# Register reads, transposes, mask order and a table split in the first expert layer of a token tower

**Profiler page.** How to read it: one execution, slowest core, us unless ns; L and a number is a source line. 1 busy time by engine, 2 the same in 40 slices (tenths; PEclk the granted TensorE clock), 3 DMA queues, 4 the chain that set the end, 5 groups by cost and what they waited for, 6 DMA issues and landing times. The chain is left out here.

```text
span 1999.4 us, 60846 instructions
## 1 busy us (share of the span) xinstructions
PE 1357.1 (68%) x22870; PEld 1094.0 (55%) x22870; DVE 1133.3 (57%) x3862; ACT 648.4 (32%) x2375; POOL 744.2 (37%) x1612
## 2 busy tenths in 40 slices
PE   0899622664537321999659968888888888888442
PEld 0566412321414221999626636888888888887331
DVE  4455581497346673777566854555555555554663
ACT  3555310552113300444235633222222222222221
POOL 5333313473220216455444643333333333333211
PEclk9999855797757655999867976555555555555565
DMA  3550003401300041899400000000000000000001
GB/s 63 141 215 1 1 0 112 128 21 56 98 8 0 0 169 51 256 321 327 146 0 1 2 1 1 0 0 0 0 0 0 0 0 0 0 0 0 0 1 43
DMA packets 98709, 108.12 MB, mean 54 GB/s; under 512 B 30637, under 2 KB 76274, under 8 KB 98562
## 3 DMA queue, kind: packets, MB, share of 16 engines
q1 hardware_dynamic: 79298, 91.29, 14.3%
q0 software_dynamic: 6656, 9.55, 1.6%
q10 hardware_dynamic: 12672, 6.29, 1.1%
HBM read 83.74 MB, written 27.53 MB: 56 GB/s over the span
## 5 line engine op out<-in xcount | busy, mean ns | idle before, releaser
L2381 POOL COPY r_states<-gs_h 128x16 f32 x256 | 54.3, 212 | 381.0 <-DVE gs_h L2352 381.0
L2284 PE MATMUL gs_r<-gs_h,r_wh 128*128 128x8 bf16 x2048 | 97.7, 174 | 84.1 <-DVE gs_h L2352 84.1
L2370 POOL TENSOR_TENSOR gs_now<-gs_now 128x48 f32<-128x48 f32 x516 | 136.9, 265 | 20.2
L2312 ACT ACTIVATE gs_r<-gs_r 128x16 f32<-128x16 f32 x256 | 46.9, 183 | 276.7 <-PE gs_r L2284 276.7
L2352 DVE TENSOR_TENSOR_SCAN gs_h<-gs_weigh,gs_feed 128x48 f32<-128x48 f32 x256 | 65.8, 257 | 123.0 <-ACT gs_feed L2317 123.0
L2284 PEld LDWEIGHTS gs_r<-gs_h,r_wh 128*128 128x128 f16 x2048 | 74.7, 105 | 107.3 <-DVE gs_h L2352 107.3
L2345 DVE TENSOR_TENSOR gs_rh<-gs_r,gs_h 128x16 f32<-128x16 f32 x256 | 46.3, 181 | 150.3 <-ACT gs_r L2312 150.3
L1602 POOL DMA_INDIRECT expert_rows<-e_yb,e_xb x96 | 96.2, 1002 | 93.6 <-DVE e_yb L1737 92.0
L2284 PE MATMUL gs_c<-gs_rleft,r_wh 128*128 128x8 bf16 x3072 | 118.0, 168 | 0.0
L2284 PE MATMUL gs_r<-gs_hleft,r_wh 128*128 128x8 bf16 x3072 | 118.0, 168 | 0.0
L2284 PE MATMUL gs_z<-gs_hleft,r_wh 128*128 128x8 bf16 x3072 | 117.9, 168 | 0.0
(11 more groups left out here) (547 smaller groups left out, 3714.6 us busy)
## 6 DMA issues: line engine op xcount, KB each, us to landing
f_w<-in_experts_W_dram SPq DMA_DIRECT2D x96, 512.0 KB, 5.2
tagged_in<-blank SPq DMA_DIRECT2D x12, 528.0 KB, 6.5
e_xb<-tagged_in SPq DMA_DIRECT2D x96, 66.0 KB, 4.6
ex_xb<-sorted_in SPq DMA_DIRECT2D x24, 256.0 KB, 5.2
sorted_out<-ex_yb ACTq DMA_DIRECT2D x16, 256.0 KB, 2.4
sorted_in<-zeros SPq DMA_DIRECT2D x6, 512.0 KB, 6.0
sorted_out<-ex_ylate ACTq DMA_DIRECT2D x8, 256.0 KB, 3.2
f_rows<-expert_rows SPq DMA_DIRECT2D x8, 256.0 KB, 5.2
```

Of the source, the lines that this page charges most:

```text
L2284: last = nc.tensor.matmul(bank[g][i][:, m * B:m * B + B], t.wh_parts[wpart][:, g, k, m * P:m * P + P], parts[hpart][:, k * B:k * B + B], s ...
L2312: nc.scalar.activation(r[:, i], bank[R][i][:], ACT.Sigmoid).then_inc(r_ready, 1)
L2370: g.tensor_tensor(now[k][:, slot].rearrange("p g w -> p (g w)"), full, full.bitcast(BF16)[:, 1:6 * W:2], ALU.subtract).then_inc(np_ready[k ...
L2381: g.tensor_copy(states[:, :, :, bass.ds(n, 1)].rearrange("p k b o -> p (k b o)"), h[:, (u + 1) % RH, :, 2]).then_inc(copied, 1)
```

**Old kernel.**

| what | us |
|---|---|
| time, median of 3 runs (1999.82 to 2001.9) | 2000.38 |
| the profiled execution: its time, its span | 2001.11, 1999.4 |
| busy in the span: PE, PEld, DVE, ACT, POOL | 1357.1, 1094.0, 1133.3, 648.4, 744.2 |
| embedding: last row gather issued from, to | 32.40, 33.40 |
| route: last row scatter issued from, to | 320.22, 321.19 |
| first product: TensorE's first transpose | 335.68 |
| second product: first load issued, TensorE's first transpose | 491.33, 503.25 |
| spline: first predicated copy, end of the last output | 382.90, 485.60 |
| spline: weights `Wu_T` asked for | 365.54 |

**Computes.**

```python
tile_scores = (in_sigs @ tile_sigs.T).reshape(N, C, TPC)
sc = jnp.take_along_axis(tile_scores, best_c[:, None, None], axis=1)[:, 0, :]
local_best = jnp.argmax(sc, axis=-1)
tidx = best_c * TPC + local_best
h = jnp.einsum('nd,nhd->nh', xf, Wd[tidx])
hn = jax.nn.sigmoid(h)
idx = jnp.clip((hn * GRID).astype(jnp.int32), 0, GRID - 1)
base = jnp.take_along_axis(spline_bases[tidx], idx[..., None], axis=-1)[..., 0]
slope = jnp.take_along_axis(spline_slopes[tidx], idx[..., None], axis=-1)[..., 0]
local_pos = hn * GRID - idx.astype(h.dtype)
hs = base + slope * local_pos
y = jnp.einsum('nh,ndh->nd', hs, Wu[tidx]) * scale[tidx][:, None]
return x + y.reshape(B, S, D)
```

**Patch.** The 32 register reads of overflow block numbers, and the transposes of the picks with their copies to bf16, go from `expert_product` and `spline` into `route`. In `spline` the first gather comes first on GpSimd, the weights for the second product are asked for once two pairs have been gathered, a small sigmoid runs ahead of the first real one, ScalarE makes low masks ahead of the second tile's high masks, and the remainder is made by three operations behind chunks 4, 5 and 6 instead of two behind chunk 1. `split_tables` works in two halves and its load is issued ahead of the early weights.

```diff
@@ embed
+            tables_sync(sp)
             start_weight_loads(nc, t, sp, EARLY, t.early_in)
             t.early_count = t.arrived_count
-            tables_sync(sp)
@@ route, tensor
+            if pickT is not None:
+                for g in range(4):
+                    for k in range(4):
+                        last = nc.tensor.transpose(flipped[g][0:E, P * k:P * k + P], picks[0][:, 4 * g + k], t.ident[:])
+                    last.then_inc(picks_turned, 1)
+                pe.wait_ge(ids_ready, 1)
+                t.late = []
+                for m in range(0, OVER, 8):
+                    t.late += list(nc.values_load_multi_w_load_instructions(t.block_expert[0:1, E + m:E + m + 8],
+                                                                            engines=[mybir.EngineType.PE], min_val=0, max_val=E - 1)[1])
@@ route, scalar
+                for g in range(4):
+                    act.wait_ge(picks_turned, g + 1)
+                    for up in range(2):
+                        nc.scalar.activation(pickT[E * up:E * up + E, 512 * g:512 * g + 512], flipped[g][0:E], ACT.Copy).then_inc(pickT_ready, 1)
@@ route, vector
-            link(v.tensor_copy(t.block_expert[:], ids[:]))
+            v.tensor_copy(t.block_expert[:], ids[:]).then_inc(ids_ready, 1)
+            dve.wait_ge(ids_ready, 1)
@@ expert_product, tensor
-            late = []
-            for m in range(0, OVER, 8):
-                late += list(nc.values_load_multi_w_load_instructions(t.block_expert[0:1, E + m:E + m + 8], engines=[mybir.EngineType.PE],
-                                                                      min_val=0, max_val=E - 1)[1])
@@ split_tables
     def vector(dve):
         v = nc.vector
         v.memset(t.tables_1[E:P].bitcast(F32), 0.0)
-        dve.wait_ge(opened, 1)
-        v.tensor_tensor(full[:], full[:], t.tables_2[0:E], ALU.subtract).then_inc(closed, 1)
-        dve.wait_ge(opened, 3)
-        v.tensor_tensor(full[:], full[:], t.tables_1[0:E], ALU.subtract).then_inc(closed, 1)
+        for i in range(2):
+            dve.wait_ge(first, i + 1)
+            v.tensor_tensor(part(full, i), part(full, i), part(t.tables_2[0:E], i), ALU.subtract).then_inc(closed, 1)
+        for i in range(2):
+            dve.wait_ge(second, 2 * i + 2)
+            v.tensor_tensor(part(full, i), part(full, i), part(t.tables_1[0:E], i), ALU.subtract).then_inc(closed, 1)
...
+        for i in range(2):
+            s.activation(part(t.tables_2[0:E], i), part(full, i), ACT.Copy).then_inc(first, 1)
+        for i in range(2):
+            act.wait_ge(closed, i + 1)
+            s.activation(part(t.tables_1[0:E], i), part(full, i), ACT.Copy).then_inc(second, 1)
+            s.activation(part(t.tables_2[E:P], i), part(full, i), ACT.Copy).then_inc(second, 1)
+        for i in range(2):
+            act.wait_ge(closed, i + 3)
+            s.activation(part(t.tables_1[0:E], i), part(full, i), ACT.Copy).then_inc(third, 1)
@@ spline, sync
+            for pair in range(2):
+                sp.wait_ge(gathered[pair], 32)
             sp.dma_start(t.tile_weights[:], t.inp["Wu_T"].rearrange("e h d -> h e d")).then_inc(up_in, 16)
@@ spline, scalar
-            for g in range(4):
-                act.wait_ge(turned, g + 1)
-                for up in range(2):
-                    nc.scalar.activation(pickT[E * up:E * up + E, 512 * g:512 * g + 512], bank(g)[0:E], ACT.Copy).then_inc(pickT_ready, 1)
             act.wait_ge(thresholds, 2)
+            nc.scalar.activation(settled[:], below[:, 0:1], ACT.Sigmoid)
             sigmoids(0)
             act.wait_ge(u_ready, 1)
             for pair in range(PAIRS):
-                for u in range(2):
-                    masks(2 * pair + u)
+                n = 2 * pair
+                high_masks(n)
+                low_masks(n)
+                low_masks(n + 1)
+                if pair == 0:
+                    open_cells(n)
+                    open_cells(n + 1)
+                high_masks(n + 1)
                 if pair + 1 < PAIRS:
                     sigmoids(pair + 1)
-                for u in range(2):
-                    n = 2 * pair + u
-                    act.wait_ge(expanded, 2 * CHUNKS * pair + u + 1)
-                    nc.scalar.activation(sel[:, n % SLOTS], tabs[u][:, 0], ACT.Copy).then_inc(opened, 1)
+                if pair:
+                    open_cells(n)
+                    open_cells(n + 1)
@@ spline, gpsimd
+            gather(0)
+            g.tensor_scalar(below[:], t.iota64[:, 0:G], -SMALL / G, None, ALU.mult).then_inc(thresholds, 1)
             g.tensor_scalar(short[:], t.iota64[:, 0:G], SMALL / G, None, ALU.mult).then_inc(thresholds, 1)
-            g.tensor_scalar(below[:], t.iota64[:, 0:G], -SMALL / G, None, ALU.mult).then_inc(thresholds, 1)
-            gather(0)
+            pick_tile(0)
+            pick_tile(1)
             gather(1)
@@ spline, vector
+            def steps(pair):
+                i = pair % 2
                 dve.wait_ge(gap_ready, pair + 1)
-                v.scalar_tensor_tensor(out=over[:, i], in0=gap[:, i], scalar=0.0, in1=gap[:, i],
-                                       op0=ALU.is_gt, op1=ALU.subtract).then_inc(over_ready, 1)
+                v.tensor_scalar(step[:, i], gap[:, i], 0.0, None, ALU.is_gt).then_inc(step_ready, 1)
+
+            def remainders(pair):
+                i = pair % 2
+                dve.wait_ge(step_ready, pair + 1)
+                v.tensor_tensor(over[:, i], step[:, i], gap[:, i], ALU.subtract).then_inc(over_ready, 1)
...
-                    if q == 1:
+                    if q == 4:
+                        gaps(pair)
+                    if q == 5:
+                        steps(pair)
+                    if q == 6:
                         remainders(pair)
```

More of the change, by code:

```diff
@@ L690, with route @@
 OVER = 32
-def route(nc, t, name, picks, scatter_first=None, rows=P):
+def route(nc, t, name, picks, scatter_first=None, rows=P, pickT=None):
     K = len(picks)
@@ L710, in route @@
         pc = ctx.enter_context(nc.psum_tensor(f"{name}_count", [P, E], F32))
-        merged, counted, ranked, chain_s, slot_ready = sem("merged"), sem("counted"), sem("ranked"), sem("chain"), sem("slot_ready")
+        merged, counted, ranked, chain_s, slot_ready, ids_ready = (
+            sem(n) for n in ("merged", "counted", "ranked", "chain", "slot_ready", "ids_ready"))
+        picks_turned, pickT_ready = sem("picks_turned"), sem("pickT_ready")
+        flipped = [ctx.enter_context(nc.psum_tensor(f"{name}_flipped{i}", [P, 512], F32)) for i in range(4)] if pickT is not None else None
         block = ctx.enter_context(nc.Block())
@@ L737, in _ @@
             last.then_inc(ranked, 1)
+            if pickT is not None:
[8 more added lines that the diff above has]
+                                                                            engines=[mybir.EngineType.PE], min_val=0, max_val=E - 1)[1])
+        if pickT is not None:
+            @block.scalar
+            def _(act):
+                for g in range(4):
+                    act.wait_ge(picks_turned, g + 1)
+                    for up in range(2):
+                        nc.scalar.activation(pickT[E * up:E * up + E, 512 * g:512 * g + 512], flipped[g][0:E], ACT.Copy).then_inc(pickT_ready, 1)
+                act.wait_ge(pickT_ready, 8)
         @block.vector
@@ L880, in multiply @@
                     else:
-                        w = weights[:, bass.ds(late[PER * (s - OWN) + n], 1)].rearrange("p o d -> p (o d)")
+                        w = weights[:, bass.ds(t.late[PER * (s - OWN) + n], 1)].rearrange("p o d -> p (o d)")
                         last = nc.tensor.matmul(plate[2 * (s % 2) + n // 4][0:HALF_ROWS, D * (n % 4):D * (n % 4) + D], x, w, start=True, stop=True)
                 last.then_inc(multiplied, 1)
-            late = []
-            for m in range(0, OVER, 8):
-                late += list(nc.values_load_multi_w_load_instructions(t.block_expert[0:1, E + m:E + m + 8], engines=[mybir.EngineType.PE],
-                                                                      min_val=0, max_val=E - 1)[1])
             if weights_there is not None:
@@ L1001, in split_tables @@
 def split_tables(nc, t, full):
-    tables_in, opened, closed = (t.sem("tables_" + n) for n in ("in", "opened", "closed"))
+    tables_in, first, second, third, closed = (t.sem("tables_" + n) for n in ("in", "first", "second", "third", "closed"))
+    part = lambda a, i: a[:, TABLE // 2 * i:TABLE // 2 * i + TABLE // 2]
     def sync(sp):
@@ L1018, in scalar, with spline @@
         act.wait_ge(tables_in, 16)
[L1019 to L1025, removed]
+        for i in range(2):
[7 more added lines that the diff above has]
+            s.activation(part(t.tables_1[0:E], i), part(full, i), ACT.Copy).then_inc(third, 1)
+        act.wait_ge(third, 2)
     return sync, vector, scalar
-def spline(nc, t, raw, out, pick, scattered, up_in):
+def spline(nc, t, raw, out, pickT, scattered, up_in):
     CHUNKS = G // 2
```

(47 more changed lines are left out.)

**Outcome.** The edit saved 1.7% of the run time.

The changed kernel takes 1966.55 us (median of 4 runs, 1965.75 to 1967.43) against 2000.1 us of the kernel before on the same chip: ratio 0.9833, 95% interval 0.9816 to 0.985. That is 33.6 us less; the spans of the two profiled executions differ by 33.8 us.

What follows compares the result with a forecast made beforehand. The prediction took one core's serial chain of stages, in its first 500 us, to pass savings to the end: 3.5 + 14 + 7.5 - 2.3 + 7.5 = 30 us, so 2000.4 becomes 1970 us, likely 1963 to 1980.

Steps and rivals of the forecast that it cites:

- the spline's start: Start of the spline: rows about 4.5 us earlier, table load's 1.28 us mostly hidden, one high-mask set off the path: 7.5 us saved.
- the products: Both expert products: TensorE's 12 us idle are 32 register reads; moved into routing, 7 us saved in each, 14 in all.
- the pairs: Spline pairs: remainder moved to chunk 4 and later misses GpSimd's long subtraction; 7 x 1.4 less 8 x 0.3, 7.5 us saved.
- the new wait: Spline: third pair's gather hangs on the second sigmoid, which moves less than VectorE; one stall, about 2.3 us lost.
- the embedding: Table split: earlier load and overlapping halves shorten the chain; then row gathers bind, perhaps held up by four subtractions: 3.5 us saved.
- The case for a slower end: Products, gathers, pairs: 12 us are loads' own time, later weights delay gathers, remainder meets GpSimd; 2006 us; slower: chance 0.02.

**Why the prediction was right, and where its terms were off.**

It forecast 1970 us, between 1963 and 1980, by five terms; measured were 1966.55 us. Four of the five had the right sign and mechanism with a size that was off, and one, the spline's start, credited a gain to parts that do not bring it. The sum came close in part by luck: against the marks of the two traces the products gave 3.4 us more than forecast, the pairs 1.4 more and the new wait cost 0.9 less, while the embedding and the spline's start gave 1.2 and 1.1 less.

**The main cause: register reads ahead of both products.** Each product began with TensorE reading 32 overflow block numbers into registers. It stood idle for 12.25 and 11.88 us after its first row load was asked for, with no releaser in the profile. With these reads alone moved into routing, where TensorE waits for scatters anyway, the first transpose came 2.99 and 2.83 us after the load, and the kernel took 1981.67 us instead of 2001.43: 19.8 of the 33.6 us. Routing grew by nothing (23.84 us from its first scatter to the first load before, 23.82 with the reads in it). The prediction named this rightly, and sized it at 14 us, because it let TensorE then wait about 5 us for a load, the profile's median landing over the loads of both products. The first load has no other ahead of it: 2.86 and 3.86 us in the changed kernel, so 17.4 us were saved there. With the reads alone moved it was 18.3. The rest of the 19.8 is small: 0.8 us between the first product's first transpose and the spline's first copy, 0.4 behind the second product's, and differences in stretches that this edit did not touch.

The reads themselves are not among the profile's busy time. An upper bound for one is the second product's idle 11.88 us over 32, or 0.37 us, with whatever else TensorE's program does there; no run times a single read. The Trainium skill, page "Runtime: NRT & Kernel Launch", section "Instruction fetch mechanics", states about 200 ns per register, even in bulk, for loads of registers from HBM. The reads here are from SBUF, and no run compares the two.

**The remainder moved away from GpSimd.** Forecast: in seven pairs one of VectorE's small operations no longer loses 1.4 us beside GpSimd's long subtraction, less 0.3 us in each of eight pairs for one more operation, 7.5 us (7 x 1.4 less 8 x 0.3 is 7.4). Measured: the usual pair went from 12.96 to 11.62 us. With the new three operations back in the old place behind chunk 1, one of them was stretched from 0.28 to 1.65 us beside GpSimd's long subtraction, a pair took 13.46 us, and the kernel 1979.61 us, 13.1 us more than the changed one; about 0.5 us of each pair came of the three standing in a row, the rest of the stretched one. So the place, not the form, was the cost. The extra operation cost about 0.1 us and not 0.3: the last pair, which never met GpSimd's subtraction, took 11.61 us before and 11.69 after. Not all seven pairs escaped: in the first, an operation still takes 1.07 us instead of 0.42 beside GpSimd. The whole term is the shortening from the first copy to the last output plus the new wait, 7.5 + 1.4 = 8.9 us. The Trainium skill, page "SBUF — State Buffer", section "Who interferes with whom", states that when VectorE runs in a 2-port mode, which it says `tensor_scalar` can enter, whichever of VectorE and GpSimd issues first gets a port pair that they share for its whole instruction, and that the other fully blocks. The trace agrees: in the third pair GpSimd's subtraction began 0.35 us ahead of the stretched `tensor_scalar`, which ended 0.15 us behind it.

**The spline's start.** Forecast: 7.5 us from rows that arrive earlier, a hidden table load and one set of high masks off the path; then one wait of 2.3 us. Measured: 6.4 us from TensorE's first transpose in the product to the first predicated copy, of which about 0.6 lie in the product, and one wait of 1.42 us. The step that failed is that the parts were added up, as if the start hung on ScalarE alone. With the weights asked for first again, the rows came 3.0 us later and the copy only 1.2, as GpSimd was busy with the next gathers. With the masks tile by tile again, the first copy came 1.85 us later but the second pair not later at all: in the changed kernel it waits for the third pair's gather, and that hangs on the second sigmoid, as the prediction said. So of this term the order of the masks brings nothing to the end, and the later weights 1.2 us by the trace, which the times (1967.39 against 1966.55 us) do not resolve. What remains, the table load's 1.28 us hidden, the gather issued ahead of two small operations and the turned picks made ready in routing, was not tried part by part. The prediction gave the picks no term.

**The table in the embedding.** Forecast: 3.5 us. Measured: 2.33 us. That the gathers would bind and would be held up by the subtractions was right; four gathers took 9.37 us of issue instead of 4, 5.4 us lost where the kernel before lost 3.3, and the last gather's rows were waited for until 37.69 us. With the table in whole pieces and the load still early, two gathers took 5.19 and 4.95 us, 8.1 us lost instead of 5.4, and the next stage began 2.9 us later than in the changed kernel (43.29 us). Two traces of kernels with the old table have it at 42.73 and 43.25: the early load alone gains nothing that shows, since it moves the second long subtraction from behind the gathers into them. With the early load, the halves are what pays; halves with the old late load were not run.

**The case for a slower end.** The prediction's strongest case against itself put the 12 us down to the loads' own time, let the later weights delay every pair's gather, and let the remainder still meet GpSimd. The DMA engines' mean busy share was indeed 0.98 over the wait, but with the transfers of all twelve loads; TensorE needed one. From the third pair on VectorE waits for nothing, and only the first pair still meets GpSimd.

**What to carry to other kernels.**

Idle time ahead of an engine's first instruction that ends by "issue" is worth a look at what its program does there that the profile does not count; register reads belong where that engine waits anyway, and are made once. Where VectorE's small operation is stretched or GpSimd's issue is, look for the other engine's long operation in the same stretch and move one of them: here a move of some microseconds within the pair was enough. Before crediting a reordering by the first instruction that it brings forward, follow the second milestone behind it: here 1.85 us at the first copy were 0 at the second pair.

**What the runs showed of the hardware that was not expected.**

- An indirect gather's issue on GpSimd is held when it starts during a plain f32 subtraction of VectorE with both operands in SBUF: 1.00 us alone, 4.34, 4.95 and 5.19 us beside subtractions of 4.42 us, 1.90 to 2.83 us beside those of about 2.3 us. The held ones beside the long subtractions ended 0.87 to 0.88 us behind them. A gather whose issue had begun 0.34 us ahead of such a subtraction still took 1.00 us, and so did those beside ScalarE's copies alone. The Trainium skill, page "SBUF — State Buffer", section "Who interferes with whom", tells of a probe in which such a two-input operation did not stall a transfer issued by GpSimd, and infers a reason; here the measurement decides otherwise, for gathers that take their row numbers from SBUF.
- The same subtraction is not lengthened by the gathers: 4.42 us whether the gather started before it or after.
- Small operations of VectorE that hang on each other cost more in a row than between independent copies: with the remainder's three in a row the last pair, where GpSimd makes no subtraction, took 12.21 us, with copies between them 11.69. Each waits for a semaphore of the one before; how much of the cost is the semaphore and how much the engine no run separates.
